# Attention of one transformer block on Trainium2: three PSUM banks of transposed halves used as one ring

## The chip, the cores and the metric

The kernel runs on one core of a Trainium2 chip. The metric is the device time in microseconds (us) of one launch, the median of three runs. The engines named below are TensorE (PE in the profile; its weight loads have a row of their own, PEld), VectorE (DVE), ScalarE (ACT), GpSimd (POOL) and SyncE (SP), which issues the DMAs.

## The reference, cut to what matters

Two layers run one after the other on x of 4 x 1024 x 512: a low-rank conditioning, and a transformer block with 16 heads of 32. The change is in the attention of the second layer:

```python
scores = jnp.einsum('bhqd,bhkd->bhqk', q / math.sqrt(HEAD_DIM), k)
scores = scores + attention_bias          # 4 x 16 x 1024 x 1024, float32
scores = jnp.where(src_mask, -jnp.inf, scores.astype(jnp.float32))
probs = jax.nn.softmax(scores, axis=-1).astype(v.dtype)
ctx = jnp.einsum('bhqk,bhkd->bhqd', probs, v)
```

## The kernel before

Four stages follow each other with a barrier between them: conditioning, projections (q, k and v go to scratch in DRAM), attention, feed-forward. Only the attention is touched. Its unit of work is one head and 128 queries, so a score tile of 128 x 1024; there are 64 heads (an "octet" each: 8 units, r = 0 to 7) and 512 units. Four octets make a group; there are 16 groups: the first and the last are written out, those between are one loop body of 32 units whose wait counts are held in registers.

For unit j the engines do this:

- SP loads the 128 x 1024 float32 bias (512 KB) into one of 16 buffers, when the exponentials of the unit 16 before are done (lines 950 and 951), and per octet the head's q and k (lines 916, 917). POOL adds the mask to the bias (line 987), except for r = 3.
- PE multiplies the scores, two matmuls of 512 columns into one of two buffers p_s (line 1005); for r = 3 it adds the mask itself with two more (line 1009).
- DVE adds scores and bias and takes the row's maximum (line 1146). ACT takes the exponential and the row's sum (line 1084) into one of four buffers prob.
- PE transposes prob in eight blocks of 128 x 128 (line 1023): four into half A (keys 0 to 511), four into half B (keys 512 to 1023), each half one PSUM bank of 512 float32.
- ACT copies half A to probt (line 1093, `half_a`), DVE copies half B (line 1155, `half_b`).
- PE multiplies probt of the octet before with the values (line 1037), eight matmuls of 256 columns between the halves of units r = 1, 3, 5 and 7; after r = 7 two transposes of reciprocal sums (line 1049), which ACT copies (line 1106) and DVE multiplies in (line 1170).

All orders are written out by hand. PE, for each j: scores(j+3), half A of j, in odd units the values, half B of j. DVE: bias and maximum of j+3, then the copy of half B of j. ACT: exponential of j+2, then the copy of half A of j. Each engine works strictly in its order.

The three banks are split by half. Half A always goes to p_ta; the transposes of A(j) wait until ACT has copied A(j-1) out (line 1017, semaphore ta_set). Half B goes to p_tb0 or p_tb1 by turns; B(j) waits until DVE has copied B(j-2) (line 1020, tb_set). A(j) also waits for prob of its unit (line 1016).

Of the kernel before, what the change touches and what calls it, by code (L numbers as in the profile page):

```python
# [850 lines left out]
def attention(nc, io, keep, scratch):  # L851
# [5 lines left out]
    with ExitStack() as ctx:  # L857
# [13 lines left out]
        ctxn = k.sb("ctxn", [P, 2, QP])  # L871

        p_s = [k.ps(f"p_s{i}", [P, S]) for i in range(2)]
        p_ta, p_tb = k.ps("p_ta", [P, 512]), [k.ps(f"p_tb{i}", [P, 512]) for i in range(2)]

        p_pair = k.ps("p_pair", [P, 512])
        p_ctx, p_rec = p_pair[:, 0:QP], p_pair[:, QP:2 * QP]
# [9 lines left out]

        VALUES_AT = ((), (0, 1), (), (2, 3), (), (4, 5), (), (6, 7))
        UG = HG * NQT
        bias_u = io["fside_Bx16xSxS_0"].rearrange("b h (t p) k -> (b h) t p k", p=P)  # L890
        q_h = scratch["q"].rearrange("o s r n -> o (s r) n")
        key_h = scratch["k"].rearrange("o s r n -> o (s r) n")
# [2 lines left out]
        def masked_before(j):  # L895

            return sum(i % NQT not in PE_MASKS for i in range(j))

        def groups(eng, group):
            group(0, True, False)  # L900
# [91 lines left out]
        @block.tensor  # L992
        def _(pe):
            def scores(g, j):
                h, r = divmod(j, NQT)
                at_least(pe, score_set, UG * g + j - 1)
                if r == 0:
                    pe.wait_ge(q_in[h % 2], 16 * (HG // 2 * g + h // 2 + 1))
                    pe.wait_ge(key_in[h % 2], 16 * (HG // 2 * g + h // 2 + 1))
                on_pe = r in PE_MASKS  # L1000
                if on_pe:
                    pe.wait_ge(mask_in[r], 16 * (g // HG + 1))
                for n in range(S // 512):
                    cols = slice(n * 512, (n + 1) * 512)
                    last = pe.matmul(p_s[j % 2][:, cols], q[:, h % 2, r * P:(r + 1) * P], key[:, h % 2, cols], start=True, stop=not on_pe)  # L1005
                if on_pe:
                    for n in range(S // 512):
                        cols = slice(n * 512, (n + 1) * 512)
                        last = pe.matmul(p_s[j % 2][:, cols], keep["identb"][:, :], mask[:, r, cols], start=False, stop=True)
                last.then_inc(qk_ps, 1)  # L1010

            def transposes(g, j, half):
                unit_no = UG * g + j
                if half == 0:
                    bank, made = p_ta, ta_ps
                    pe.wait_ge(prob_set, unit_no + 1)
                    at_least(pe, ta_set, unit_no)
                else:
                    bank, made = p_tb[j % 2], tb_ps
                    at_least(pe, tb_set, unit_no - 1)  # L1020
                for c in range(NKC // 2):
                    kc = half * (NKC // 2) + c
                    last = pe.transpose(bank[:, c * P:(c + 1) * P], prob[:, j % NPROB, kc * P:(kc + 1) * P], keep["ident"][:, :])  # L1023
                last.then_inc(made, 1)

            def values(g, h, kc):

                octet = HG * g + h
                if kc == 0:
                    pe.wait_ge(ta_set, NQT * (octet + 1))  # L1030
                    pe.wait_ge(tb_set, NQT * (octet + 1))
                    at_least(pe, ctx_set, octet)
                if h == 0 and kc % 2 == 0:
                    pe.wait_ge(val_in[kc // 2], 16 * (g + 1))
                for u in range(NQP):
                    rows = slice(u * HD, (u + 1) * HD)
                    last = pe.matmul(p_ctx[rows, :], val[:, kc, h * HD:(h + 1) * HD], probt[:, h % 2, u, kc, :],  # L1037
                                     start=kc == 0, stop=kc == NKC - 1)
                if kc == NKC - 1:
                    last.then_inc(ctx_ps, 1)  # L1040
                elif kc % 2:
                    last.then_inc(pv_ps, 1)

            def reciprocals(g, h):
                octet = HG * g + h
                pe.wait_ge(spread_set, octet + 1)
                at_least(pe, ctx_set, octet)
                for t in range(2):
                    last = pe.transpose(p_rec[:, t * P:(t + 1) * P], spread[:, t * NQP:(t + 1) * NQP, :].rearrange("p u d -> p (u d)"),
                                        keep["ident"][:, :])  # L1050
                last.then_inc(rec_ps, 1)

            def group(g, first, last):
                for j in range(UG):
                    h, r = divmod(j, NQT)
                    then = ahead(g, j + SCORES_AHEAD, last)
                    if then:
                        scores(*then)
                    of = None if first and h == 0 else (g, h - 1) if h else (g - 1, HG - 1)
                    transposes(g, j, 0)  # L1060
                    for kc in VALUES_AT[r] if of else ():
                        values(*of, kc)
                    transposes(g, j, 1)
                    if of and r == NQT - 1:
                        reciprocals(*of)

            for j in range(SCORES_AHEAD):
                scores(0, j)
            groups(pe, group)
            for kc in range(NKC):  # L1070
                values(NG - 1, HG - 1, kc)
            reciprocals(NG - 1, HG - 1)

        @block.scalar
        def _(act):
            def exponentials(g, j):
                h, r = divmod(j, NQT)
                s = UG * g + j
                act.wait_ge(score_set, s + 1)
                at_least(act, tb_ps, s - NPROB + 1)  # L1080
                if r == 0:
                    at_least(act, recip_set, HG * g + h - 1)
                col = r % 2 * NQP + r // 2
                act.activation(prob[:, j % NPROB, :], bias[:, j % NBIAS, :], ACT.Exp, bias=negmax[:, h % 2, col:col + 1], scale=-1.0,  # L1084
                               accum_out=total[:, h % 2, col:col + 1]).then_inc(prob_set, 1)

            def half_a(g, j):
                h, r = divmod(j, NQT)
                act.wait_ge(ta_ps, UG * g + j + 1)
                if r == 0:  # L1090
                    at_least(act, ctx_ps, HG * g + h - 1)
                t = r % 2
                act.activation(probt[:, h % 2, r // 2, 0:NKC // 2, t * P:(t + 1) * P], p_ta[:, :].rearrange("p (c n) -> p c n", n=P),  # L1093
                               ACT.Copy).then_inc(ta_set, 1)

            def spread_recip(g, h):
                octet = HG * g + h
                act.wait_ge(recip_set, octet + 1)
                at_least(act, rec_ps, octet)
                act.activation(spread[:, :, :], recip[:, h % 2, :].unsqueeze(2).to_broadcast([P, NQT, HD]), ACT.Copy).then_inc(spread_set, 1)  # L1100

            def reciprocals(g, h):
                octet = HG * g + h
                act.wait_ge(rec_ps, octet + 1)
                at_least(act, ctx_set, octet)
                act.activation(recipt[:, :], p_rec, ACT.Copy).then_inc(rec_set, 1)

            def group(g, first, last):
                for j in range(UG):
                    h, r = divmod(j, NQT)  # L1110
                    then = ahead(g, j + EXP_AHEAD, last)
                    if then:
                        exponentials(*then)
                    half_a(g, j)
                    if first and h == 0:
                        continue
                    of = (g, h - 1) if h else (g - 1, HG - 1)
                    if r == 3:
                        spread_recip(*of)
                    if r == NQT - 1:  # L1120
                        reciprocals(*of)

            for j in range(EXP_AHEAD):
                exponentials(0, j)
            groups(act, group)
            spread_recip(NG - 1, HG - 1)
            reciprocals(NG - 1, HG - 1)

        @block.vector
        def _(dve):  # L1130
# [18 lines left out]
            def half_b(g, j):  # L1149
                h, r = divmod(j, NQT)  # L1150
                dve.wait_ge(tb_ps, UG * g + j + 1)
                if r == 0:
                    at_least(dve, ctx_ps, HG * g + h - 1)
                t = r % 2
                dve.tensor_copy(probt[:, h % 2, r // 2, NKC // 2:NKC, t * P:(t + 1) * P],  # L1155
                                p_tb[j % 2][:, :].rearrange("p (c n) -> p c n", n=P)).then_inc(tb_set, 1)

            def reciprocals(g, h):

# [482 lines left out]
```

## Time and profile before

| | |
|---|---|
| median of 3 runs | 2461.97 us (2456.68 to 2463.46) |
| profiled execution, its own time | 2458.5 us |
| its span, first to last instruction | 2456.7 us |
| first and last transposes of prob | 502.4 and 1566.9 us |
| busy over the span | PE 94%, DVE 66%, ACT 51%, POOL 48% |
| busy between 600 and 1500 us | PE 99%, DVE 90%, ACT 88%, POOL 90% |

The attention takes some 1065 us of the span. A busy PE is not a PE at its peak: a matmul's row lasts longer than the distance to the start of the next one (four transposes of 272 ns each start 109 ns apart), so a short hold-up between two matmuls doesn't show as idle time. Distances between starts tell it. In merged rows of the timeline "x4" is four instructions, with the time from the first start to the last end.

### The profile page before, as it was taken

What the parts mean: (1) busy time and instruction counts of PE and PEld (TensorE: products, weight loads), DVE (VectorE), ACT (ScalarE), POOL (GpSimd) and SP (SyncE); (2) the same over time, 40 slices, a digit from 0 to 9 for tenths busy, and PEclk for the clock granted to TensorE, in tenths of its full rate; (3) what the DMA queues carried; (4) which work ended last, traced back from release to release, by engine and by line L of the source; (5) the groups of instructions that cost most, each with busy time, mean ns of one, the idle gap of its engine ahead of it and who ended that gap; (6) DMA issues with size and microseconds to landing.
All of it is one profiled execution on the core that took longest, in us unless ns stands there. A gap on an engine that the chain in (4) does not pass through costs nothing. (4 is left out here: it accounts for less than half of the span.)

```text
span 2456.7 us, 45629 instructions
## 1 busy us (share of the span) xinstructions
PE 2304.2 (94%) x14725; PEld 1679.1 (68%) x14725; DVE 1610.5 (66%) x2869; ACT 1262.4 (51%) x2202; POOL 1170.4 (48%) x705
## 2 busy tenths in 40 slices
PE   6599989879999999999999999779999999999999
PEld 1367667656666666666666666457787787877887
DVE  6456556468889888898988889555444444444443
ACT  2134333368888888888888888532211212112121
POOL 4333332189998998899879988111000010000100
PEclk9699999989999999999999999889999999999999
DMA  6378888899999999999999999242201211011100
GB/s 231 107 263 304 285 286 285 304 405 356 329 331 372 331 331 330 371 328 332 340 344 351 336 340 328 68 132 74 78 26 64 67 40 56 30 64 61 46 34 18
DMA packets 242873, 539.06 MB, mean 219 GB/s; under 512 B 29805, under 2 KB 83053, under 8 KB 242810
## 3 DMA queue, kind: packets, MB, share of 16 engines
q1 hardware_dynamic: 232312, 525.35, 60.2%
q10 hardware_dynamic: 10498, 12.94, 1.6%
q8 instruction: 31, 0.51, 0.1%
q14 instruction: 32, 0.26, 0.0%
HBM read 420.73 MB, written 117.47 MB: 219 GB/s over the span
## 5 line engine op out<-in xcount | busy, mean ns | idle before, releaser
L987 POOL TENSOR_TENSOR b_bias<-b_bias,b_mask 128x1024 f32<-128x1024 f32 x448 | 946.1, 2151 | 149.3 <-DMA b_mask<-mask_scratch 76.3
L1084 ACT ACTIVATE b_prob<-b_bias,b_negmax 128x1024 f32<-128x1024 f32 x512 | 588.4, 1149 | 99.2 <-DVE b_negmax L1146 96.0
L1146 DVE CUSTOM_DVE_ANT_0 b_bias<-b_p_s,b_bias 128x1024 f32<-128x1024 f32 x512 | 619.9, 1211 | 28.3 <-POOL b_bias L987 16.8
L1155 DVE COPY b_probt<-b_p_tb 128x512 f32<-128x512 f32 x512 | 352.6, 689 | 100.6 <-PE b_p_tb L1023 100.6
L1494 ACT ACTIVATE f_act_f<-f_p_h,f_b 128x512 f32<-128x512 f32 x128 | 87.2, 686 | 579.9 <-PE f_p_h L1407 579.9
L1005 PE MATMUL b_p_s<-b_key,b_q 128*128 128x512 f32 x1024 | 366.4, 439 | 19.8 <-DMA b_q<-q_scratch 14.5
L1355 POOL TENSOR_TENSOR f_yb<-f_y,f_b 128x512 f32<-128x512 f32 x32 | 41.2, 1287 | 714.4 <-DVE f_y L1522 705.8
L1023 PEld LDWEIGHTS b_p_ta<-k_ident,b_prob 128*128 128x128 f32 x2048 | 235.8, 141 | 132.2 <-issue 81.1
L1023 PE MATMUL b_p_ta<-k_ident,b_prob 128*128 128x128 f32 x2048 | 315.4, 277 | 8.8 <-ACT b_probt L1093 3.6
L1023 PE MATMUL b_p_tb<-k_ident,b_prob 128*128 128x128 f32 x2048 | 322.4, 280 | 0.0
L1093 ACT ACTIVATE b_probt<-b_p_ta 128x512 f32<-128x512 f32 x512 | 298.9, 584 | 18.2 <-PE b_p_ta L1023 9.1
L1023 PEld LDWEIGHTS b_p_tb<-k_ident,b_prob 128*128 128x128 f32 x2048 | 228.5, 141 | 104.0 <-issue 104.0
L1407 PE MATMUL f_p_h<-f_ht_hi,f_w 128*128 128x512 f32 x1024 | 265.3, 402 | 22.0 <-DVE f_act_f L1562 10.1
L1037 PE MATMUL b_p_pair<-b_probt,b_val 128*32 128x256 f32 x4096 | 274.2, 386 | 1.1 <-DVE b_ctxn L1170 1.1
L1407 PEld LDWEIGHTS f_p_h<-f_ht_hi,f_w 128*128 128x128 f32 x1024 | 193.4, 190 | 72.0 <-DVE f_act_f L1562 12.7
L1420 PE MATMUL f_p_o<-f_w,f_act_hi 128*128 128x512 f32 x512 | 202.9, 396 | 0.0
L1422 PE MATMUL f_p_o<-f_w,f_act_lo 128*128 128x512 f32 x512 | 202.8, 396 | 0.0
L1421 PE MATMUL f_p_o<-f_w,f_act_hi 128*128 128x512 f32 x512 | 202.6, 396 | 0.0
L1562 DVE SCALAR_TENSOR_TENSOR f_act_f<-f_p_h,f_b,f_act_f 128x512 f32<-128x512 f32 x128 | 95.9, 749 | 119.3 <-ACT f_act_f L1494 119.3
L1005 PEld LDWEIGHTS b_p_s<-b_key,b_q 128*128 128x128 f32 x1024 | 156.0, 192 | 22.3 <-DMA b_q<-q_scratch 10.4
L1037 PEld LDWEIGHTS b_p_pair<-b_probt,b_val 128*32 128x32 f32 x4096 | 107.7, 109 | 88.3 <-issue 44.3
L1407 PE MATMUL f_p_h<-f_ht_lo,f_w 128*128 128x512 f32 x512 | 142.2, 400 | 0.0
(199 smaller groups left out, 2830.0 us busy)
## 6 DMA issues: line engine op xcount, KB each, us to landing
b_bias<-in_fside_Bx16xSxS SPq DMA_DIRECT2D x512, 512.0 KB, 5.4
b_key<-k_scratch SPq DMA_DIRECT2D x64, 512.0 KB, 5.8
b_q<-q_scratch SPq DMA_DIRECT2D x64, 512.0 KB, 6.7
q_scratch<-a_out_hi SPq DMA_DIRECT2D x64, 256.0 KB, 2.4
q_scratch<-a_out_lo SPq DMA_DIRECT2D x64, 256.0 KB, 2.4
k_scratch<-a_out_hi SPq DMA_DIRECT2D x64, 256.0 KB, 3.9
k_scratch<-a_out_lo SPq DMA_DIRECT2D x64, 256.0 KB, 3.4
c_xin<-in_x SPq DMA_DIRECT2D x4, 2048.0 KB, 13.1
```

Source lines behind the costliest of these rows:

```text
L987: pool.tensor_tensor(bias[:, buf, :], bias[:, buf, :], mask[:, r, :], ALU.add).then_inc(masked, 1)
L1005: last = pe.matmul(p_s[j % 2][:, cols], q[:, h % 2, r * P:(r + 1) * P], key[:, h % 2, cols], start=True, stop=not on_pe)
L1023: last = pe.transpose(bank[:, c * P:(c + 1) * P], prob[:, j % NPROB, kc * P:(kc + 1) * P], keep["ident"][:, :])
L1037: last = pe.matmul(p_ctx[rows, :], val[:, kc, h * HD:(h + 1) * HD], probt[:, h % 2, u, kc, :], start=kc == 0, stop=kc == NKC - 1)
L1084: act.activation(prob[:, j % NPROB, :], bias[:, j % NBIAS, :], ACT.Exp, bias=negmax[:, h % 2, col:col + 1], scale=-1.0, accum_out=total[:, ...
L1093: act.activation(probt[:, h % 2, r // 2, 0:NKC // 2, t * P:(t + 1) * P], p_ta[:, :].rearrange("p (c n) -> p c n", n=P), ACT.Copy).then_inc ...
L1146: dve.tensor_tensor_reduce(bias[:, j % NBIAS, :], p_s[j % 2][:, :], bias[:, j % NBIAS, :], -1.0, NO_KEY, ALU.add, ALU.min, negmax[:, h % 2 ...
L1155: dve.tensor_copy(probt[:, h % 2, r // 2, NKC // 2:NKC, t * P:(t + 1) * P], p_tb[j % 2][:, :].rearrange("p (c n) -> p c n", n=P)).then_inc ...
L1407: last = pe.matmul(p_h[f % 2][:, :], left, right, start=i == 0, stop=i == len(products) - 1)
L1420: pe.matmul(p_o[t][:, :], hi, w2[0][:, f, :], start=f == 0, stop=False)
L1421: pe.matmul(p_o[t][:, :], hi, w2[1][:, f, :], start=False, stop=False)
L1422: last = pe.matmul(p_o[t][:, :], lo, w2[0][:, f, :], start=False, stop=f == FC - 1)
```

## The change

The three banks become one list p_t of three, used by turns over half units: the n-th half of a group (n = 2j for A of unit j, 2j + 1 for B) goes to bank n mod 3. A group has 64 halves, and 64 is not a multiple of 3, so the last one (n = 63) goes to bank 1 instead of 0; the next group then begins with banks 0, 1, 2 again. The function `bank_before` finds the half that used the same bank last, and the transposes wait for the copy of that half: an A copied by ACT or a B copied by DVE. ACT copies still the A halves and DVE the B halves, each now from the bank that the list names.

So A(j) waits for DVE's copy of B(j-2) (and as before for prob of j), and B(j) waits for ACT's copy of A(j-1). Two places differ, once a group: B of the group's last unit waits for the copy of B one unit before, and B of the group's first unit for the copy of B of the unit just before it. The values' matmuls, the sizes of all buffers and the number of instructions stay.

```diff
-        p_ta, p_tb = k.ps("p_ta", [P, 512]), [k.ps(f"p_tb{i}", [P, 512]) for i in range(2)]
+        p_t = [k.ps(f"p_t{i}", [P, 512]) for i in range(3)]
...
         UG = HG * NQT
+        T_BANK = [n % 3 for n in range(2 * UG - 1)] + [1]
...
+        def bank_before(n):
+
+            return next(i for i in range(n - 1, n - 2 * UG, -1) if T_BANK[i % (2 * UG)] == T_BANK[n])
...
             def transposes(g, j, half):
-                unit_no = UG * g + j
+                n = 2 * j + half
+                bank, made = p_t[T_BANK[n]], (ta_ps, tb_ps)[half]
+                before = bank_before(n)
                 if half == 0:
-                    bank, made = p_ta, ta_ps
-                    pe.wait_ge(prob_set, unit_no + 1)
-                    at_least(pe, ta_set, unit_no)
+                    pe.wait_ge(prob_set, UG * g + j + 1)
+                if before % 2 == 0:
+                    at_least(pe, ta_set, UG * g + before // 2 + 1)
                 else:
-                    bank, made = p_tb[j % 2], tb_ps
-                    at_least(pe, tb_set, unit_no - 1)
+                    at_least(pe, tb_set, UG * g + before // 2 + 1)
...
-                act.activation(probt[:, h % 2, r // 2, 0:NKC // 2, t * P:(t + 1) * P], p_ta[:, :].rearrange("p (c n) -> p c n", n=P),
+                act.activation(probt[:, h % 2, r // 2, 0:NKC // 2, t * P:(t + 1) * P], p_t[T_BANK[2 * j]][:, :].rearrange("p (c n) -> p c n", n=P),
...
-                                p_tb[j % 2][:, :].rearrange("p (c n) -> p c n", n=P)).then_inc(tb_set, 1)
+                                p_t[T_BANK[2 * j + 1]][:, :].rearrange("p (c n) -> p c n", n=P)).then_inc(tb_set, 1)
```

No instruction changes its place on any engine; what changes is the bank and what is waited for. On PE, at an octet's start in the first group, these rows stand before (semaphores carry the name that their number had in an earlier stage: c_gmix_set is ta_set, c_mixed_set is tb_set, c_mixt_set is prob_set, c_gate_set tells that a score buffer is free):

```order
L1009 MATMUL b_p_s1<-b_mask,k_identb 128x512 x2
L1023 MATMUL b_p_ta<-k_ident,b_prob 128x128 [waits c_gmix_set,c_mixt_set]
L1023 MATMUL b_p_ta<-k_ident,b_prob 128x128 x3
L1023 MATMUL b_p_tb0<-k_ident,b_prob 128x128 [waits c_mixed_set]
L1023 MATMUL b_p_tb0<-k_ident,b_prob 128x128 x3
L1005 MATMUL b_p_s0<-b_key,b_q 128x512 [waits c_gate_set]
L1005 MATMUL b_p_s0<-b_key,b_q 128x512
L1023 MATMUL b_p_ta<-k_ident,b_prob 128x128 [waits c_gmix_set,c_mixt_set]
```

and these after, at the same place on PE:

```order
L1014 MATMUL b_p_s1<-b_mask,k_identb 128x512 x2
L1029 MATMUL b_p_t2<-k_ident,b_prob 128x128 [waits c_mixed_set,c_mixt_set]
L1029 MATMUL b_p_t2<-k_ident,b_prob 128x128 x3
L1029 MATMUL b_p_t0<-k_ident,b_prob 128x128 [waits c_gmix_set]
L1029 MATMUL b_p_t0<-k_ident,b_prob 128x128 x3
L1010 MATMUL b_p_s0<-b_key,b_q 128x512 [waits c_gate_set]
L1010 MATMUL b_p_s0<-b_key,b_q 128x512
L1029 MATMUL b_p_t1<-k_ident,b_prob 128x128 [waits c_mixed_set,c_mixt_set]
```

The waits for the two copies have changed places: half A now waits for DVE's semaphore, half B for ACT's.

## Rows read from the trace of the kernel before

**Rows 1.** The page's first line.

```profile
span 2456.7 us, 45629 instructions
```

**Rows 2.** Busy time by stretch; columns as headed: PE, PEld, DVE, ACT, POOL, clock, DMA.

```profile
core 0: us, PE busy (x) PEld busy (x) DVE busy (x) ACT busy (x) POOL busy (x), PEclk, DMA share, GB/s
600.00:1500.00 900.00, 895.27 (x8048) 612.71 (x8046) 808.99 (x1416) 790.01 (x1416) 809.05 (x384) 1.00 0.94 339
530.00:560.00 30.00, 25.76 (x218) 17.24 (x219) 21.50 (x39) 20.69 (x38) 30.00 (x15) 0.94 1.03 409
```

**Rows 3.** Waits from 600 to 1500 us: waiter, awaited: us, times, longest.

```profile
PEld b_p_tb L1023 <- issue: 89.3, 217, 0.4
...
PEld b_p_ta L1023 <- issue: 69.5, 205, 0.5
...
POOL b_bias L987 <- DMA b_mask<-mask_scratch: 24.5, 8, 5.2
...
PEld b_p_ta L1023 <- ACT b_prob L1084: 7.0, 13, 0.6
```

**Rows 4.** Timeline of one octet: start us, length us, engine, line [idle before].

```profile
922.78 0.71 PE L1005 MATMUL b_p_s<-b_key,b_q 128*128 128x512 f32 x2
...
924.48 0.59 ACT L1093 ACTIVATE b_probt<-b_p_ta 128x512 f32<-128x512 f32 x1
...
924.57 0.71 PE L1005 MATMUL b_p_s<-b_key,b_q 128*128 128x512 f32 x2
925.18 0.42 PEld L1023 LDWEIGHTS b_p_ta<-k_ident,b_prob 128*128 128x128 f32 x4 [0.33 <-issue]
925.21 0.63 PE L1023 MATMUL b_p_ta<-k_ident,b_prob 128*128 128x128 f32 x4
...
927.18 0.71 PE L1005 MATMUL b_p_s<-b_key,b_q 128*128 128x512 f32 x2
927.46 0.69 DVE L1155 COPY b_probt<-b_p_tb 128x512 f32<-128x512 f32 x1 [0.41 <-PE b_p_tb L1023]
...
927.73 0.60 PE L1023 MATMUL b_p_ta<-k_ident,b_prob 128*128 128x128 f32 x4
...
928.52 0.71 PE L1005 MATMUL b_p_s<-b_key,b_q 128*128 128x512 f32 x2
929.08 0.42 PEld L1023 LDWEIGHTS b_p_ta<-k_ident,b_prob 128*128 128x128 f32 x4 [0.28 <-issue]
929.11 0.63 PE L1023 MATMUL b_p_ta<-k_ident,b_prob 128*128 128x128 f32 x4
...
930.54 0.58 ACT L1093 ACTIVATE b_probt<-b_p_ta 128x512 f32<-128x512 f32 x1
...
931.96 0.47 PEld L1023 LDWEIGHTS b_p_tb<-k_ident,b_prob 128*128 128x128 f32 x4
...
932.42 0.71 PE L1005 MATMUL b_p_s<-b_key,b_q 128*128 128x512 f32 x2
...
933.18 0.63 PE L1023 MATMUL b_p_ta<-k_ident,b_prob 128*128 128x128 f32 x4
...
936.50 0.71 PE L1005 MATMUL b_p_s<-b_key,b_q 128*128 128x512 f32 x2
...
937.09 0.63 PE L1023 MATMUL b_p_ta<-k_ident,b_prob 128*128 128x128 f32 x4
...
939.27 0.71 PE L1005 MATMUL b_p_s<-b_key,b_q 128*128 128x512 f32 x2
```

**Rows 5.** Timeline at the boundary of two groups, columns as in rows 4.

```profile
906.16 0.69 DVE L1155 COPY b_probt<-b_p_tb 128x512 f32<-128x512 f32 x1 [0.33 <-PE b_p_tb L1023]
...
907.42 0.47 PEld L1023 LDWEIGHTS b_p_tb<-k_ident,b_prob 128*128 128x128 f32 x4
...
907.88 0.71 PE L1005 MATMUL b_p_s<-b_key,b_q 128*128 128x512 f32 x2
...
908.72 0.63 PE L1023 MATMUL b_p_ta<-k_ident,b_prob 128*128 128x128 f32 x4
```

## The prediction

> **What bounds the kernel now.** I read the busy time by stretch first. Between 600 and 1500 us PE is busy 895.3 of 900 us, DVE 809.0, ACT 790.0 and POOL 809.1, at a granted clock of 1.00 (the 2.4 GHz level) [rows 2]. Three engines have a tenth of their time free, PE has none that shows. The DMA engines' share is 0.94 at 339 GB/s; in 530 to 560 us, where the ring of bias buffers is first filled, the share is 1.03 at 409 GB/s [rows 2], so the demand is 339/409 = 83% of what they can move. PE bounds this stage, and the question is whether it works without hold-ups.
>
> The list of waits seems to say so: in 900 us no wait of PE itself stands there, only idle time of its weight loads, most of it "issue" [rows 3]. The counts say more. Idle before the loads of half A: 205 times "issue" and 13 times the exponentials, together 218. An octet lasts 16.49 us (scores of its first iteration at 922.78, of the next at 939.27 [rows 4]), so 900 us hold 54.6 octets, and 218 is 4.0 an octet: one for every odd unit and none for an even one. That is a regular hold-up, and I looked for its cause in the timeline. In unit r = 1 ACT copies half A of the unit before from 924.48 for 0.59, so to 925.07, and the weight load for the next half A starts at 925.18, 0.11 later [rows 4]. The bank is p_ta, free at 925.07: PE waited for ACT's copy, though the profile writes "issue". (The 217 idle times before half B, 0.41 each by 89.3/217 [rows 3], come after the values' matmuls in the same odd units; the copy that B(j) waits for there had ended long before, so I leave them as they are, as the cost of going from one kind of matmul to the other.)
>
> **What one hold-up costs** is the distance from the scores' start to the start of half A. In the even units, whose load runs ahead, it is 927.73 - 927.18 = 0.55 us. In the odd ones of this octet it is 925.21 - 924.57 = 0.64 (r = 1), 929.11 - 928.52 = 0.59 (r = 3), 933.18 - 932.42 = 0.76 (r = 5) and 937.09 - 936.50 = 0.59 (r = 7) [rows 4]. The sum over 4 x 0.55 is 2.58 - 2.20 = 0.38 us an octet. A second, smaller part: four transposes that were held up take 0.63 us, four whose weights were loaded ahead 0.60 [rows 4], since the second transpose of a held-up half starts later. That is 0.03, four times 0.12. Together 0.50 us an octet. At the boundary of two groups the first odd unit has 908.72 - 907.88 = 0.84 [rows 5] in place of 0.64, 0.20 more.
>
> **The change, part by part.** *The wait removed.* A(j) no longer waits for ACT's copy of A(j-1). It asks for prob of its unit, whose exponential stands in ACT's order before that very copy (exponential of j+1, then the copy of A(j-1), and prob of j comes one step earlier still), so prob is never the later one. All of 0.38 goes if nothing else is late, and the 0.12 with it if a load that runs ahead helps an odd unit as it does an even one; its next matmuls are the values, so this isn't shown by any row. Bounds for that part: 0 and 0.12; I take 0.12, since the four transposes are the same instructions.
>
> *The wait added to half A*: DVE's copy of B(j-2). It needs to be done before the load of A(j). For r = 3 the copy of B of r = 1 runs from 927.46 for 0.69, to 928.15; the load starts at 929.08 now and some 0.04 earlier then [rows 4]. That leaves 0.89, of which 0.11 is the delay from a copy's end to the load: 0.78 us to spare. Behind this wait on PE stand the values, half B, and the next scores, for which DVE and then ACT would wait.
>
> *The wait added to half B*: ACT's copy of A(j-1), which was waited for half a unit earlier before. The closest is r = 4: copy from 930.54 for 0.58, to 931.12, load at 931.96 [rows 4], 0.84 later, so 0.73 to spare. If PE comes 0.2 earlier there and ACT doesn't, 0.5 is left. In odd units the values lie between, a full us more.
>
> *The two odd places of a group.* B of the first unit now waits for the copy of B of the unit just before: 906.16 + 0.69 = 906.85 against a load at 907.42 [rows 5], 0.57 later and 0.46 to spare. B of the last unit waits for a copy two halves back with values between. Both cost nothing as long as DVE is no more than 0.46 us later than now.
>
> *What is late next.* If PE gains 0.50 the octet is 15.99 us. The floor of an engine is its busy share of the present octet: POOL 16.49 x 809.05/900 = 14.8, DVE the same, ACT 14.5, and the DMA engines 0.83 x 16.49 = 13.7 [rows 2]. All are under 15.99, so PE stays the bound. POOL must also not run out of its lead: when a new batch's masks are loaded it is held up, 24.5 us in all, for three such places in this stretch [rows 3], so 8.2 us each. It wins 15.99 - 14.8 = 1.2 us of lead an octet, and between two such places lie 16 octets, 19 us. Enough.
>
> *Number of instructions and their kinds*: unchanged on all engines. Cost of the new bank addresses: nothing, and no work is moved.
>
> **The sum.** There are 64 octets. The first two are held up by the bias loads (DMA share 1.03 up to 560 us [rows 2]) and gain nothing. 62 x 0.50 = 31.0. Boundaries inside the steady part: 13 x 0.20 = 2.6. Together 33.6 us. Nothing after the attention depends on it but by its end. The profiled execution has its own time of 2458.5 us (span 2456.7 [rows 1]) and would come to 2424.9. The median shown is 2461.97, 3.5 above the profiled one; from it the sum gives 2428.4. I say 2427 us.
>
> **The Trainium skill** has a rule that speaks against rings over banks. First what the row shows: while PE already goes round three banks with four hold-ups an octet, the granted clock is 1.00 over 900 us, the 2.4 GHz level, throughout [rows 2]. "TensorE: Matmul & The Clock Gate", section "A second HAM failure mode: psum-queue depth-cycling", says that a kernel which cycles through banks in each iteration idled so often for short times that its clock went up and down. By the rule the time would rise by what the lower level costs; by the row it stays out, and the change takes idle time away rather than adding it. It is a rival below, priced from rows.
>
> **The rivals.**
> 1. *Only the wait goes, the start-up cost stays.* For it: the values follow the odd half A in any case, and no row shows them after a half whose weights were loaded ahead. Gain 62 x 0.38 + 2.6 = 26.2, time 2435.8 from the median, 2432.3 from the profiled one. I name 2435.
> 2. *The feed takes part of it.* POOL's or DMA's rhythm, with less slack, holds PE up after a mask reload. For it: shares of 0.90 and 0.94 [rows 2]. Against: the floors of 14.8 and 13.7. If half of the gain went, 2461.97 - 17 = 2445.
> 3. *The hold-up is not the bank.* Then the distance of 0.11 from ACT's copy to the load would be chance, and the odd units keep their 0.64. Against: 218 in 54.6 octets, only in odd units. Time 2462, no change.
> 4. *Slower: DVE's copy becomes the gate.* A(j) now hangs on DVE, whose copy of B(j-2) stands behind the bias step of j+1, which itself waits for POOL. If DVE runs later by more than 0.78 us at the odd units, PE is held up there by the rest; from 0.50 us of new hold-up an octet on, thus a DVE 0.9 us later in each of the four odd units (0.78 + 0.50/4), the kernel is slower. Twice that, 1.0 an octet, gives 62 x 0.5 = 31 more, 2493. Against: DVE's 10% idle time, 1.6 us an octet, is itself waiting for PE.
> 5. *Slower: the clock falls.* At a mean of 0.97 over the attention (1065 us) the loss is 32 us and the gain is gone; the stretch from 530 to 560 us had 0.94 [rows 2]. At 0.94 the loss is 64 us, time 2492. Against: it is 1.00 with more idle time than there will be. The Trainium skill's section named above describes such a loss.
>
> **How the numbers follow.** Forecast (2420 to 2431) 0.62; rival 1 0.20; rival 2 0.06; rival 3 0.07; rival 4 0.03; rival 5 0.02. The range takes the first three: from 2416 (the profiled 2424.9 less the 3.5 of run-to-run spread and some 5 for hold-ups that were larger than in the octet I read) to 2446. A measurement of this kernel can tell 0.3%, 7 us, from no change: faster 0.88, within 0.08, slower 0.04 (a part of rival 4 falls within).
>
> **What would show it.** In the profile after: octets of 16.0 us (16.1 with rival 1) counted between scores of the same unit, without the longer one at a group's boundary; from scores to half A 0.55 us in all units, and four transposes in 0.60 in odd ones too; the 218 idle times before half A gone; DVE, ACT and POOL busier by 3% between 600 and 1500 us; the clock at 1.00. Wrong would be: an octet of 16.49, or new hold-ups before half B of r = 4 or before the first B of a group.

## The result and the profile after

The changed kernel took 2426.6 us (median of 4 runs, 2420.29 to 2432.66), the kernel before 2462.54 us (4 runs): a ratio of 0.9859 with a 95% interval of 0.9829 to 0.9889, so 1.4% faster. The forecast was 2427.

First the busy time by stretch, with the columns of [rows 2]:

```profile
core 0: us, PE busy (x) PEld busy (x) DVE busy (x) ACT busy (x) POOL busy (x), PEclk, DMA share, GB/s
600.00:1500.00 900.00, 896.19 (x8278) 651.95 (x8335) 837.47 (x1467) 807.34 (x1465) 837.51 (x397) 1.00 0.96 352
```

PE's busy time has hardly moved (896.2 for 895.3), though it does 3% more work in the same 900 us. What tells is the others: DVE 837 for 809, ACT 807 for 790, POOL 838 for 809, and the DMA engines move 352 GB/s in place of 339. The clock is at 1.00, the 2.4 GHz level, as before.

The waits of the same stretch (waiter, awaited: us, times, longest), which answer to [rows 3]:

```profile
PEld b_p_t L1029 <- issue: 93.0, 226, 0.4
...
DVE b_probt L1161 <- PE b_p_t L1029: 52.8, 217, 0.3
POOL b_bias L992 <- DMA b_bias<-in_fside_Bx16xSxS: 40.3, 36, 2.3
```

Before there were two entries for half A (205 and 13 times) and one for half B (217). Now there is one for both halves, with 226 times of 0.41 us (93.0/226). That is the idle time behind the values, four times in each of 900/15.98 = 56 octets. The one before half A is gone. The two other rows are waits of engines that aren't the bound; they were longer before, so neither engine has come nearer to holding PE up:

```profile
DVE b_probt L1155 <- PE b_p_tb L1023: 82.8, 218, 0.5
...
POOL b_bias L987 <- DMA b_bias<-in_fside_Bx16xSxS: 66.4, 45, 2.6
```

And the timeline of an octet of the changed kernel (start, length, engine, line), from the scores of its first iteration on; it answers to [rows 4]:

```profile
915.65 0.71 PE L1010 MATMUL b_p_s<-b_key,b_q 128*128 128x512 f32 x2
...
917.44 0.71 PE L1010 MATMUL b_p_s<-b_key,b_q 128*128 128x512 f32 x2
...
917.99 0.60 PE L1029 MATMUL b_p_t<-k_ident,b_prob 128*128 128x128 f32 x4
...
918.51 1.07 PE L1043 MATMUL b_p_pair<-b_probt,b_val 128*32 128x256 f32 x16
...
920.21 0.69 DVE L1161 COPY b_probt<-b_p_t 128x512 f32<-128x512 f32 x1 [0.29 <-PE b_p_t L1029]
...
921.27 0.71 PE L1010 MATMUL b_p_s<-b_key,b_q 128*128 128x512 f32 x2
921.58 0.59 PEld L1029 LDWEIGHTS b_p_t<-k_ident,b_prob 128*128 128x128 f32 x4
921.81 0.60 PE L1029 MATMUL b_p_t<-k_ident,b_prob 128*128 128x128 f32 x4
...
925.09 0.71 PE L1010 MATMUL b_p_s<-b_key,b_q 128*128 128x512 f32 x2
925.21 0.58 ACT L1099 ACTIVATE b_probt<-b_p_t 128x512 f32<-128x512 f32 x1
925.41 0.59 PEld L1029 LDWEIGHTS b_p_t<-k_ident,b_prob 128*128 128x128 f32 x4
925.64 0.60 PE L1029 MATMUL b_p_t<-k_ident,b_prob 128*128 128x128 f32 x4
...
931.62 0.71 PE L1010 MATMUL b_p_s<-b_key,b_q 128*128 128x512 f32 x2
```

Three things are to be seen. The octet takes 931.62 - 915.65 = 15.97 us (16.49 before; over the steady part the two lengths 15.97 and 15.99 take turns, the group boundaries among them). From scores to half A it is 0.55, 0.54 and 0.55 us in r = 1, 3 and 5. And in r = 5 half A begins at 925.64 while ACT is still copying the half A before (925.21 to 925.79): that overlap was impossible while both halves shared one bank, and it is the gain itself.

### The profile page after: what moved, and what is told of

The parts are those of the page before. It is cut to its first block and busy times, and to the rows that moved or that the text cites. A ratio compares the mean times of both kernels' runs of the same rounds, so it can differ in the third digit from the quotient of the medians.

```text
span 2430.9 us, 45550 instructions
## 1 busy us (share of the span) xinstructions
PE 2279.5 (94%) x14661; PEld 1705.3 (70%) x14725; DVE 1613.2 (66%) x2869; ACT 1251.8 (51%) x2202; POOL 1169.4 (48%) x705
## 5 line engine op out<-in xcount | busy, mean ns | idle before, releaser
L1029 PEld LDWEIGHTS b_p_t<-k_ident,b_prob 128*128 128x128 f32 x4096 | 476.1, 141 | 179.9 <-issue 105.0
L1029 PE MATMUL b_p_t<-k_ident,b_prob 128*128 128x128 f32 x4096 | 588.7, 277 | 1.2 <-ACT b_probt L1099 1.1
L1161 DVE COPY b_probt<-b_p_t 128x512 f32<-128x512 f32 x512 | 352.7, 689 | 65.6 <-PE b_p_t L1029 64.4
L1099 ACT ACTIVATE b_probt<-b_p_t 128x512 f32<-128x512 f32 x512 | 297.8, 582 | 7.8 <-PE b_p_t L1029 7.7
L1528 DVE TENSOR_TENSOR f_y<-f_p_f,f_y 128x512 f32<-128x512 f32 x32 | 22.1, 691 | 178.7 <-PE f_p_f L1386 178.7
L830 DVE TENSOR_TENSOR a_out_lo<-a_out_f,a_out_hi 128x512 fp32r<-128x512 f32 x64 | 57.0, 891 | 101.6 <-ACT a_out_hi L760 101.6
```

## The experiments

Each kernel was compared with the kernel before on the same chip (its medians there were 2458.6 to 2460.1 us). Octets are read from the trace as the distance of the mask's matmuls. Distances in units are medians over the steady part.

**The old wait put back, in all units.** In `transposes`, with the ring as it is:

```diff
                     pe.wait_ge(prob_set, UG * g + j + 1)
+                    at_least(pe, ta_set, UG * g + j)
```

(The copy that the ring itself needs is older for those A halves that wait for ACT, and is not waited for twice.)

> The changed kernel with the ring, and in it the old wait of every half A for ACT's copy of the half A before, added to the new ones. Theory (the gain is that wait alone): the octet goes back from 15.98 us to 16.49, with 0.20 more at a group's boundary, the odd units show 0.64, 0.59, 0.76 and 0.59 us from scores to half A again, and the time is that of the kernel before, 2460 +- 4 us. Rival (the gain comes from the new arrangement of the banks themselves, as TensorE never writes twice in turn to one pair of banks that the same two engines read): it stays at 2427.

Measured: 2452.2 us, ratio 0.9962 (0.9949 to 0.9975). The octet is 16.36 us, 16.61 at a group's boundary. Three quarters of the gain are gone with this one wait, and the place is right; but the octet is 0.13 us short of the 16.49 of the kernel before. The timeline of this kernel tells why:

```profile
922.56 0.59 ACT L1102 ACTIVATE b_probt<-b_p_t 128x512 f32<-128x512 f32 x1
...
922.65 0.71 PE L1010 MATMUL b_p_s<-b_key,b_q 128*128 128x512 f32 x2
923.21 0.42 PEld L1032 LDWEIGHTS b_p_t<-k_ident,b_prob 128*128 128x128 f32 x4 [0.28 <-issue]
```

ACT's copy ends at 923.15 and the load starts 0.06 later (0.07 at all four places), where it was 0.11 in the kernel before. From scores to half A it is 0.59, 0.55, 0.77 and 0.55 us in r = 1, 3, 5 and 7 (0.64, 0.59, 0.77 and 0.59 before). So three hold-ups are 0.04 to 0.05 shorter, and they make the 0.13; the one in r = 5 is as long as it was. Before r = 5 ACT has one more copy to make than elsewhere, once an octet. In the kernel before:

```profile
931.02 0.40 ACT L1100 ACTIVATE b_spread<-b_recip 128x256 f32<-128x256 f32 x1
```

The exponential and the copy that PE waits for stand behind it. That this makes the hold-up in r = 5 the longest fits the rows, but no run takes it away. Why the same wait was released faster was open; a later run takes it up.

**The old wait in even units alone.** The same line under `if j % 2 == 0`.

> The changed kernel with the old wait (ACT's copy of A(j-1)) added in even units alone. Theory (only the odd units were held up): in the profile after, the weight load of an even unit's half A starts 0.21 to 0.95 us after that copy's end, over the 0.11 that a release takes, so nothing is late: octet 15.98 us, time 2427. Rival (the wait costs something wherever it stands, as one more thing that PE's queue must pass): half of what the wait in all units costs, 2443.

Measured: 2427.1 us, ratio 0.9859 (0.9833 to 0.9884), octet 15.98. The wait costs nothing where the copy is early. The hold-ups were in odd units alone. (2427.1 us is also the time of the ring without a hold-up on this chip, and serves for comparison in the next two.)

**The old wait in r = 5 alone.** The same line under `if j % NQT == 5`.

> The changed kernel with the old wait (ACT's copy of A(j-1)) in unit r = 5 alone, the unit where it cost most. Theory: one hold-up of 0.22 to 0.29 us from scores to half A and 0.03 for the start without weights loaded ahead, so 0.25 to 0.32 an octet: octet 16.23 to 16.30 us, 62 octets, 15 to 20 us, time 2442 to 2447. The other three odd units stay at 0.55. Rival (the four hold-ups are one delay that the engines pass on, so that one wait brings all of them back): 16.49 and 2460.

Measured: 2444.9 us, ratio 0.9934 (0.9909 to 0.9959), octet 16.25, from scores to half A 0.79 us in r = 5 and 0.55 elsewhere. A hold-up counts fully in the octet (0.24 and 0.03), and 62 x 0.27 = 17 us in the time (2444.9 less 2427.1 is 18). They are separate costs, not one delay passed on.

**Split by half the other way: two banks for A, one for B.**

```diff
-        T_BANK = [n % 3 for n in range(2 * UG - 1)] + [1]
+        T_BANK = [1 if n % 2 else n % 4 for n in range(2 * UG)]
```

> The changed kernel with the three banks split by half again, but the other way: A by turns in banks 0 and 2, B always in bank 1. So A(j) waits for ACT's copy of A(j-2), and B(j) for DVE's copy of B(j-1). Theory: no A is held up; in the profile after, the weight load of B in r = 2, 4 and 6 starts 0.10 us before DVE's copy of the B before has ended, so its matmuls come some 0.13 us later and 0.03 for the start, three times: 0.47 an octet, octet 16.45 us, time 2427 + 62 x 0.47 = 2456. Rival (only ACT's copies are late, since ACT does the exponential of j+1 before each): nothing is held up, 2427.

Measured: 2445.2 us, ratio 0.9936 (0.9913 to 0.9959), octet 16.29. The places are as expected, B of r = 2, 4 and 6, but the price is 0.31 and not 0.47:

```profile
924.88 0.71 PE L1010 MATMUL b_p_s<-b_key,b_q 128*128 128x512 f32 x2
925.16 0.69 DVE L1161 COPY b_probt<-b_p_t 128x512 f32<-128x512 f32 x1 [0.29 <-PE b_p_t L1029]
925.20 1.12 PEld L1029 LDWEIGHTS b_p_t<-k_ident,b_prob 128*128 128x128 f32 x8
925.43 1.13 PE L1029 MATMUL b_p_t<-k_ident,b_prob 128*128 128x128 f32 x8
926.32 0.71 PE L1010 MATMUL b_p_s<-b_key,b_q 128*128 128x512 f32 x2
```

The eight transposes of the unit take 1.13 us where the ring has 1.03, and the next scores follow 0.89 after the first transpose (0.79 in the ring). So each hold-up costs 0.10: half B is 0.05 late, and 0.05 more stand behind it, since after a held-up half the next scores come later (0.41 from half B to scores for 0.36). The load starts only 0.05 us after DVE's copy, which ends at 925.85; in a window from 925.8 on its row stands by itself:

```profile
925.90 0.42 PEld L1029 LDWEIGHTS b_p_t<-k_ident,b_prob 128*128 128x128 f32 x4
```

I had put 0.11 there, and 0.03 more for the start. Against the ring on the same chip (2427.1 us) the split costs 18 us with two banks for A and 33 us with two banks for B (the kernel before, 2460.1): the ring is better than both.

**The kernel before with its two waits in the other order.** The runs so far showed three delays from a copy's end to the load: 0.11, 0.07 and 0.05. In the list of PE's instructions of the kernel before, half A has a semaphore instruction of its own in front (0.051 us), which waits for ACT's copy, while the load waits for prob; half B in the run above has only the load's own wait.

```diff
-                    pe.wait_ge(prob_set, unit_no + 1)
                     at_least(pe, ta_set, unit_no)
+                    pe.wait_ge(prob_set, unit_no + 1)
```

> The kernel before, banks as they were, with the two waits of half A in the other order in the code: first ACT's copy, then prob. Why: the run with the old wait in all units came to an octet of 16.36 us and not 16.49, with the weight load 0.07 us after the copy's end instead of 0.11. In the kernel before, a semaphore instruction of its own on PE (0.051 us) waits for ACT's copy and the weight load for prob. Theory (what counts is which instruction carries the deciding wait): now the load carries it, as half B does in the run with two banks for A, where it starts 0.05 us after the copy; four hold-ups are 0.06 shorter, octet 16.25 us, time 2460 - 15 = 2445. Rival (the order in the code doesn't matter, or the 0.07 has another cause): 16.49, 2460.

Measured: 2452.6 us, ratio 0.9963 (0.9949 to 0.9978), octet 16.30 (16.37 and 16.51 for two of four in a group). The trace now has the short semaphore instruction for prob, long passed, and the load waits for ACT:

```profile
922.55 0.60 ACT L1093 ACTIVATE b_probt<-b_p_ta 128x512 f32<-128x512 f32 x1
...
923.20 0.42 PEld L1023 LDWEIGHTS b_p_ta<-k_ident,b_prob 128*128 128x128 f32 x4 [0.22 <-ACT b_probt L1093]
```

0.05 us from 923.15 to 923.20. Beside it, the profile names the releaser now (ACT's copy) where it wrote "issue" in [rows 4]. So the load that carries the deciding wait starts 0.06 us sooner than the one with a semaphore instruction before it. Two swapped lines are worth 0.4%, about a quarter of what the ring gives. That lies between the two forecasts (2445 and 2460): r = 1, 3 and 7 each gave the 0.06, in all 0.19 an octet, and r = 5 gave nothing, as in the first run. These rows show r = 5 and r = 7:

```profile
927.27 0.42 PEld L1023 LDWEIGHTS b_p_ta<-k_ident,b_prob 128*128 128x128 f32 x4 [0.46 <-ACT b_probt L1093]
927.28 0.66 PE L1023 MATMUL b_p_ta<-k_ident,b_prob 128*128 128x128 f32 x4
...
931.11 0.42 PEld L1023 LDWEIGHTS b_p_ta<-k_ident,b_prob 128*128 128x128 f32 x4 [0.22 <-ACT b_probt L1093]
931.16 0.60 PE L1023 MATMUL b_p_ta<-k_ident,b_prob 128*128 128x128 f32 x4
```

Where the load starts with its matmul (927.27 and 927.28), the four transposes take 0.66 us; where it starts 0.05 ahead, 0.60.

**Two banks in place of three.** `T_BANK = [n % 2 for n in range(2 * UG)]`.

> The changed kernel with two banks in place of three: A always in bank 0, B in bank 1, so A(j) waits for ACT's copy of A(j-1) and B(j) for DVE's of B(j-1). Theory (the hold-ups add up): the 0.50 us of the kernel before at the A halves and the 0.31 of the run with one bank for B, so an octet of 15.98 + 0.50 + 0.31 = 16.8 us, time 2427 + 62 x 0.81 + 3 = 2480. Rival (a hold-up at A gives DVE the time that B would have waited for): 16.5, 2460, and the third bank was worth nothing in the split by half.

Measured in a single run: 2465.3 us beside 2458.9 of the kernel before, octet 16.53 (16.73 at a boundary). The rival was right. With half B held up in r = 2, 4 and 6, the half A behind it in r = 3 and 7 comes late enough of itself (0.55 from scores: its load still follows the copy by 0.11, but starts 0.09 ahead of its matmul, and nothing is late), and that of r = 5 is held up by 0.08 in place of 0.22. Hold-ups on one engine cover each other. Against the kernel before the octet is 0.04 longer: its third bank, used for B, was worth next to nothing.

**Bank n mod 3 for all 64 halves.** `T_BANK = [n % 3 for n in range(2 * UG)]`.

> The changed kernel with bank n mod 3 for all 64 halves, so that a group's last B and the next group's first A use bank 0 one after the other. Theory: the first A of a group waits for DVE's copy of the B just before it, whose end its load now follows by 0.03 us where 0.05 to 0.11 are needed: a hold-up of 0.1 us or less, 15 times, under 2 us: 2428. All other octets 15.98. It tells what the exception at the group's last half is worth.

Measured in a single run: 2424.8 us, octets 15.97 and 15.99 at the boundaries too. The weight load of a group's first A does wait (it follows DVE's copy by 0.11 us, for 0.03 in the ring), but it still starts 0.12 ahead of its matmul, for 0.21, and the matmul isn't later. With the value steps where they are, the exception at the group's last half is worth nothing that can be seen.

**The values in three batches.** If PE alone bounds the stage now, work saved on it should count. The change between transposes and values costs PE time on both sides.

```diff
-        VALUES_AT = ((), (0, 1), (), (2, 3), (), (4, 5), (), (6, 7))
+        VALUES_AT = ((), (0, 1, 2), (), (), (3, 4, 5), (), (6, 7), ())
```

> The changed kernel with the eight value steps of an octet in three batches (3, 3 and 2, in units r = 1, 4 and 6) in place of four of two. One change of TensorE between transposes and values less in each octet; in the profile after it costs 0.53 - 0.43 = 0.10 us before the values, about 0.14 behind them and 0.41 - 0.36 = 0.05 before the next scores. Theory (PE alone bounds the stage, so what is saved on it counts): octet 15.98 - 0.29 = 15.69 us, up to 15.80 if the less even rhythm costs something; 62 octets, 11 to 18 us, time 2409 to 2416. Rival (DVE or ACT, at 93% and 90%, is by now as near to the bound as PE): 15.98, 2427 or more.

Measured: 2411.9 us, ratio 0.9804 (0.9785 to 0.9824), as the theory had it. The octet is 15.70 us in three of four and 15.92 in the last of a group, where B, with no values ahead of it now, waits for the copy of the B just before it.

**The values in two batches**, of four in r = 1 and r = 5:

> The same with two batches of four value steps, in units r = 1 and 5. If PE alone were the bound: two changes less, octet 15.40 us, time 2391. But three units in a row now have no values and take PE 1.34 us each, 4.0 in all, where DVE and ACT take 1.75 us each, 5.25, and the ring gives PE a lead of about 0.6 us over DVE's copy: I expect new hold-ups of some 0.4 to 0.6 us an octet in the units before the second batch, so an octet of 15.8 to 16.0 us and a time of 2416 to 2428, no better than three batches.

Measured: 2421.2 us, ratio 0.9846 (0.9819 to 0.9872), octet 15.80, and 16.43 for the last of a group. The hold-up sits before the second batch:

```profile
932.58 0.60 PE L1029 MATMUL b_p_t<-k_ident,b_prob 128*128 128x128 f32 x4
...
932.72 0.58 ACT L1099 ACTIVATE b_probt<-b_p_t 128x512 f32<-128x512 f32 x1
...
933.35 0.42 PEld L1029 LDWEIGHTS b_p_t<-k_ident,b_prob 128*128 128x128 f32 x4 [0.41 <-ACT b_probt L1099]
```

Half B of r = 4 starts its load at 933.35, 0.05 after ACT's copy of A of r = 3 (to 933.30), 0.33 us late. Here the ring's second wait decides, that for ACT, and not DVE's copy, which I had named: an exponential and a copy of ACT take about 1.75 us (1.16 and 0.58), and a unit of PE without values takes 1.34. The time is in the range I gave, for another wait.

**The values in three batches in the kernel before.** The same edit there.

> The kernel before, banks split by half as they were, with the values in three batches (r = 1, 4 and 6). Theory (an A is held up wherever the unit before it has no values): now five units an octet, r = 0, 1, 3, 4 and 6, may be held up in place of four, each by 0.04 to 0.25 us; that takes back a part of the 0.29 us that the fewer changes save, so an octet of 16.3 to 16.4 us, time 2447 to 2455. Rival (the two savings are independent): 16.20, 2441.

Measured: 2476.6 us, ratio 1.007 (1.0053 to 1.0087), octet 16.81. Slower than the kernel before, and 22 us above the upper end of what I had expected (2455). The half A of r = 4 is the cause:

```profile
932.85 0.71 PE L1005 MATMUL b_p_s<-b_key,b_q 128*128 128x512 f32 x2
933.47 0.57 ACT L1093 ACTIVATE b_probt<-b_p_ta 128x512 f32<-128x512 f32 x1
...
934.15 0.42 PEld L1023 LDWEIGHTS b_p_ta<-k_ident,b_prob 128*128 128x128 f32 x4 [1.03 <-ACT b_prob L1084]
934.18 0.63 PE L1023 MATMUL b_p_ta<-k_ident,b_prob 128*128 128x128 f32 x4 [0.63 <-ACT b_probt L1093]
```

From scores to half A it is 1.33 us, 0.78 over the 0.55. (The octet is the 15.70 of the same batches in the ring and 1.11 us of hold-ups, each with its late start: 0.82 in r = 4, the rest in r = 1, 3 and 6.) ACT's copy of the half A before ends at 934.04: it stands in ACT's order behind an exponential, and PE has come through two units without values faster than ACT can. (The load's row names the exponential as releaser, the matmul's row the copy; the load starts 0.11 after the copy, so it was that.) I had expected each hold-up to stay under 0.25 since those in the old arrangement did. The same edit gains 15 us with the ring and loses 18 without.

**Three batches, and the ring's odd place moved.**

```diff
-        T_BANK = [n % 3 for n in range(2 * UG - 1)] + [1]
+        T_BANK = [n % 3 for n in range(2 * UG - 2)] + [0, 2]
```

> The changed kernel with the values in three batches (r = 1, 4 and 6) and the ring's odd place moved: banks n mod 3 up to half 61, then 0 for the last A and 2 for the last B. With three batches the last octet of each group took 15.92 us and not 15.70, since the group's last B, which now has no values ahead of it, waits for the copy of the B just before (its transposes 0.48 after A in place of 0.43, and 0.06 and 0.11 more behind). Theory: the last A has 0.28 us from ACT's copy of the A before to its load, the next group's first A 0.5, both over the 0.11 of a release; all octets 15.70, 15 x 0.22 = 3 us less, 2409 us and a ratio of 0.979 to the kernel before. Rival (the 0.22 belongs to the loop's end, not to the banks): 15.92 stays, 2412.

Measured: 2406.6 us (median of 5, 2402.2 to 2411.7), ratio 0.9784 (0.9766 to 0.9803); every octet from the third on is 15.70 us. This is the fastest version, about 20 us under the changed kernel. That the odd place was the cause of the longer octet is shown by the octets; the two times, 5 us apart, have intervals that overlap. Its busy times (columns as above):

```profile
600.00:1500.00 900.00, 900.00 (x8488) 670.60 (x8487) 838.06 (x1491) 819.89 (x1492) 849.35 (x403) 1.00 0.95 356
```

POOL is at 94%, DVE at 93% and ACT at 91%. By these shares less work on PE alone could bring the octet from 15.70 to no less than about 14.8 us (15.70 x 849/900, an estimate), where POOL would be busy throughout.

## Why the prediction was right

- *The reading of the waits.* That the 218 idle times before half A were one hold-up in each odd unit by the one bank, though the profile calls them "issue", held: with the ring they are gone, with the old wait in even units nothing changes, with it in r = 5 one of the four comes back.
- *The size of a hold-up, 0.38 us an octet.* The profile after has 0.55 in all units but r = 0, where the mask's matmuls stand between, before and after (1.00). Held.
- *The start, 0.12.* Four transposes take 0.60 now in odd units, and the values follow 0.52 after half A (917.99 to 918.51) where it was 0.56, as this row of the kernel before has it against half A at 925.21:

```profile
925.77 1.07 PE L1037 MATMUL b_p_pair<-b_probt,b_val 128*32 128x256 f32 x16
```

  The part that no row could show came in whole: the octet is 15.98 and the forecast was 15.99. Rival 1, without it, would be 16.1. (From half A to half B, with the values between, it is 1.53 us for 1.56.)
- *The boundary of groups.* No octet stands out any more, 0.20 less each, and 13 stood out before. Held. The section on the change names two odd places in a group; there are two more. Half A of a group's first and second unit use the bank of half A two units before, so they wait for ACT and not for DVE. That copy is over 2 us old there, and it costs nothing.
- *What the two new waits leave to spare.* For A of r = 3 I had 0.78 us. DVE's copy ends at 920.90 and the load starts at 921.58, 0.68 later, of which the release takes 0.05 to 0.11: some 0.6. The step had moved the load by 0.04 only, though it named the loads that run ahead: a load that isn't held up starts 0.23 before its matmul (921.58 and 921.81), not 0.03. It decided nothing here. For B of r = 4 I had 0.5 to 0.73; the trace has 0.77 from copy to load, 0.7 to spare.
- *The feed.* POOL and the DMA engines took the faster rhythm at 93% and 0.96. Rival 2 did not occur.
- *The clock.* 1.00 in the stretch, the 2.4 GHz level. The rival did not occur. The Trainium skill's "TensorE: Matmul & The Clock Gate", section "A second HAM failure mode: psum-queue depth-cycling", tells of a bf16 kernel. In this float32 kernel the clock of the stretch is 1.00 with the hold-ups and without them, so what it tells did not carry over; the prediction called it a rule, and it is one kernel's case.
- *The sum.* 33.6 us forecast. From the first scores to the last matmul of the stage the trace has 492.8 to 1572.5 us before and 497.4 to 1543.0 after, 1079.7 and 1045.6: 34.1 less. The profiled execution itself took 2432.66 us, 8 more than the 2424.9 of the sum, and that lies outside the attention (4.6 ahead of it, 3.7 behind it), where nothing was changed; the median of four runs is at 2426.6. So the mechanism and the sum are borne out by the stage itself; that the forecast of 2427 came within 1 us of the median is luck, since the four runs lie 12 us apart.

What the expectations of the runs had wrong are sizes, and once the wait: the delay of a release depends on which instruction waits (first run, fourth run), hold-ups were added where they cover each other (two banks), the wait that decides was the other one (two batches), and a hold-up was bounded by those seen in another order of work (three batches in the kernel before).

## What to carry to other kernels

When two engines empty a pool of PSUM banks, give the banks out in the order in which TensorE fills them and not by which engine empties them: each bank then has the longest time to be emptied, here 0.5 us an octet for no added work, and other arrangements (three batches of values) become worth while that lose without it. Idle time called "issue" that occurs once in each round of a loop is worth comparing with the ends of the copies; a constant distance, here 0.11 us, points to a release. Where an instruction waits for two semaphores, see that the one that comes last is carried by the instruction itself; here that was the wait written first.

## What the runs showed of the hardware

- The delay from the end of a copy out of PSUM to the start of the weight load that it releases: 0.05 us if the load itself carries the wait, 0.11 with a semaphore instruction for that one wait in front, 0.07 with a semaphore instruction that waits for two. That the number of semaphores makes the last difference is only read off these runs; it wasn't tested by itself.
- A half that was held up can cost PE more than its hold-up, and how much goes with how far its first weight load starts ahead of its first matmul. From that matmul to what follows it is 0.06 us more at 0.00 ahead (half A to half B 1.59 for 1.53, swapped waits, r = 1 and 5; half B to scores 0.41 for 0.36, two banks for A), 0.03 more at 0.03 (1.56, the kernel before), 0.01 at 0.05 (1.54, swapped waits, r = 3 and 7) and nothing at 0.09 (1.53, two banks, r = 3 and 7) or 0.23 (the ring).
- A change from 128 x 128 transposes to matmuls with 128 x 32 weights and back costs PE 0.28 us (octet 15.98 with four changes, 15.70 with three). What part of it the shape of the weights has, no run separates.
